# One value tile per attention step, transposes behind the last routed chunk, and a routed norm ahead of its sums, in a two-block transformer kernel

## The chip, the cores and the metric

One core of a Trainium2 chip runs the whole program in one launch. The metric is the device time of that launch in microseconds (us), as the median of several runs. Beside it stands one execution taken by the hardware profiler, whose span runs from the first to the last instruction of the engines.

## What is computed

The input is 2 sequences of 1024 image tokens and 128 text tokens, 64 features wide (1152 tokens each, 9 tiles of 128). In the reference, cut to what matters here:

```
h = tok(x); h = concat(h, txt(ids))          # stages a, b
h = h + attn0(layernorm(h))                  # stage c, softmax over the query axis
h = h + routed_ffn(layernorm(h))             # stage d, 2 layers of 128, 64 groups with a routed matrix each
q, k, v = heads of layernorm(h)              # stage e, 8 heads
h = h + relu(concat(sigmoid(8 * q k^T) v) @ Wo)
h = h + moe(layernorm(h))                    # stage f, 8 experts, top 2
```

All of it is in float32. A layernorm has no scale and no shift. In stage e, sigmoid(8 s) is computed as (1 + tanh(4 s)) / 2: the ones give a sum of the values over all tokens, which is added once for each head, and the rest is matmuls with the tanh tiles.

## The kernel before, in words

The order of the work on every engine is written out by hand. Each engine has its own stream of instructions, and counting semaphores join them: `then_inc` at the producer, `wait_ge` at the consumer. An instruction that waits holds everything behind it on its engine.

**Layernorm.** `norm_step` (from L372) has five steps on VectorE: 0 sum over features (L379), 1 centre (L382), 2 square (L386), 3 sum of squares and variance (L389, L391), then GpSimd raises to the power -0.5 (`rstd`, L332), then 4, VectorE multiplies and writes the result twice side by side (L398, into `xs`). TensorE transposes the tiles in groups (L434) and ScalarE, in some cases VectorE, copies them into `x_t` (L446, L1268).

**Stage c** has 18 steps, one for each key tile of each sequence: scores (L670), a maximum on VectorE (L1189), the exponential on ScalarE (L1499), the reciprocal of its sum (L1163) and the scaling of the value tile (L1170) on VectorE, and matmuls with the values (`c_pv`, L717). The routed norm of sequence 0 is spread over the last of these steps on VectorE. `transposes_pe(pe, "d", 0)` follows in TensorE's order behind the next to last step but one. `c_add` (L1179) adds the result to `h`.

**Stage d.** `d_input` (L761) makes the first hidden layer with a relu on ScalarE (L1512). Then 16 chunks follow, in the order sequence 0 layer 0, sequence 0 layer 1, sequence 1 layer 0, sequence 1 layer 1, four chunks of 288 tokens each. A chunk is 4 shared matmuls (L784) and 32 routed ones (L788) on TensorE into PSUM bank n % 4, `d_sum` (L1217) on VectorE, and a relu on ScalarE (L1519). Chunk n waits for the sum of chunk n - 4. The norm of sequence 1 is spread over the first four sums by `D_NORM`; its transposes stand behind chunks 5 and 6 (`D_TR_AT`), and the input layer of sequence 1 behind chunk 6 (`D_IN_AT`). `d_output` (L799) projects back, for tiles 0 to 8 after chunk 8 and for tiles 9 to 14 and 15 to 17 at the end, and `d_add` (L1227) adds it to `h`. GpSimd adds the output bias to `h` ahead of that (`d_bias_out`, L341); it waits for step 1 of the norm alone, and stands on GpSimd right behind `rstd`. The norm of stage e has parts for tiles 0 to 8, 9 to 14 and 15 to 17; part 0 is spread over the sums from chunk 9 on, and parts 1 and 2 follow the last two `d_add`.

**Stage e.** There are 6 windows (2 sequences, 3 chunks of 384 queries) of 4 head pairs, each of 9 key tiles: 36 steps a window, 216 in all. A step is 8 matmul instructions of `scores` (L862) into one of two pairs of banks (2, 3 and 4, 5), one tanh on ScalarE (L1540) and 8 matmul instructions of `pv` (L881) into the accumulators, banks 0, 1 in even and 6, 7 in odd windows (`acc_banks`); the two banks of the other parity are free for everything else (`side_banks`). TensorE issues `scores(n + 2)` and then `pv(n)`. `unit` (L825) makes the query side of one head pair, copied by VectorE (L1256). `values(t)` (L834) makes the 8 heads' values of token tile t in two banks; ScalarE copies the even tiles of sequence 0 (L1531) and VectorE the others (L1262).

Before the first step TensorE waits for all of stage d, transposes tiles 0 to 8, and makes unit 0 and all 9 value tiles of sequence 0, with three pairs of banks in turn (`V_PAIR`). `late_values` puts the transposes of tiles 9 to 17 at steps 1 and 2 of window 0 and the 9 value tiles of sequence 1 at the steps of `V_AT`. `UNIT_AT` has the steps at which units are made. `sum_tokens` (L1280), `value_sum` (L842) and L1284 make the sum of the values. A dummy activation (L1527) loads ScalarE's table for gelu and tanh.

The order of the work at the start of stage e on TensorE is:

```python
            for t in range(J):
                if t >= 3:
                    values_read(t - 3)
                values(t, V_PAIR[t % 3])
            values_read(7)
            scores(0)
            values_read(8)
            scores(1)
            value_sum(0, side_banks(0)[0])
```

Stage f for the chunk of queries of one window runs beside the steps of the next window (`mixture`), and for the last one behind them.

Of the kernel before, what the change touches and what calls it, by code (L numbers as in the profile page):

```python
# [33 lines left out]
J = JI + 1  # L34
# [19 lines left out]
BANK = 512  # L54
# [40 lines left out]
def program(nc, x_stack, w_stack, w_plain, w_factors, w_late, gamma_t, w_br, w_poly, ids, turns, route, w_route, out):  # L95
    with ExitStack() as ctx:
# [138 lines left out]
        D_NORM = ((0, 1), (2, 3), (), (4,))  # L235
        D_TR_AT, D_IN_AT = {5: (3, 4), 6: (5,)}, 6
# [83 lines left out]
        def _(pool):  # L320
# [157 lines left out]
        def _(pe):  # L478
# [326 lines left out]
            for n in range(NDS):  # L805
# [7 lines left out]
                if n == D_OUT_AT:  # L813
                    d_output(0)
            d_output(1)
# [30 lines left out]
            def values_read(t):  # L846

                pe.wait_ge(s(("e_v_even", "e_v_odd")[t % 2]), t // 2 + 1)
# [94 lines left out]
            for t in range(J):  # L943
                if t >= 3:
                    values_read(t - 3)
                values(t, V_PAIR[t % 3])
            values_read(7)
            scores(0)
            values_read(8)
            scores(1)  # L950
            value_sum(0, side_banks(0)[0])

            def late_values(i):

                X, Y = side_banks(0)
                if i == 1:
                    pe.wait_ge(s("e_xn"), 3)
                    pe.wait_ge(s("e_vs_copied"), 1)
                    transpose_group(pe, "e", 3)
                    transpose_group(pe, "e", 4)  # L960
                if i == 2:
                    transpose_group(pe, "e", 5)
                if i in V_AT:
                    t = J + V_AT.index(i)
                    pe.wait_ge(s("e_g"), sum(v < i for v in UNIT_AT) + 1)
                    if t > J:
                        pe.wait_ge(s("e_v_late"), t - J)
                    values(t, (X, Y))
# [27 lines left out]
            def before_unit(k, i):  # L996

                f = k - 1
                if k == 0:
                    if i == UNIT_AT[0]:  # L1000
                        pe.wait_ge(s("e_xt"), 6)
                    elif i == UNIT_AT[3]:
# [12 lines left out]
            for n in range(STEPS):  # L1015
# [8 lines left out]
                u = k * PAIRS + UNIT_AT.index(i) + 1 if i in UNIT_AT else UNITS  # L1024
# [27 lines left out]
        def _(dve):  # L1052
# [157 lines left out]
            c_add(1)  # L1210

# [18 lines left out]
            for n in range(NDS):  # L1230
                d_sum(n)
                if n == 0:
                    dve.wait_ge(s("h2"), 2)
# [136 lines left out]

            copy_unit(0)
# [8 lines left out]
            for m in range(PAIRS):  # L1380
                if m == PAIRS - 1:
                    copy_value_sum(1, side_banks(0)[0])
                copy_unit(m + 1)
                if m == 0:
                    sum_tokens(1)
                if m < PAIRS - 1:
                    for t in range(J + 3 * m, J + 3 * m + 3):
                        copy_values(t, side_banks(0), s("e_v_late"))
# [36 lines left out]
        def _(act):  # L1425
# [64 lines left out]
            for n, (b, j) in enumerate(CSTEP):  # L1490
# [14 lines left out]
                if n == 7:  # L1505
                    copy_c_values(1, 1, 5)
            transposes_act(act, "d", 0)
# [19 lines left out]
            act.activation(small[:, 8:9], stat[:, 3, 0:1], ACT.Gelu).then_inc(s("f_table"), 1)  # L1527
            for t in range(0, J, 2):
                o = V_PAIR[t % 3][0] * BANK
# [25 lines left out]
            for n in range(STEPS):  # L1555
                weights(n)
# [97 lines left out]
```

## Time and profile before

| what | value |
|---|---|
| median of 3 runs | 489.95 us |
| the 3 runs | 489.95, 488.07, 490.42 us |
| the profiled execution | 488.15 us |
| its span | 486.0 us |
| mean granted TensorE clock over the span | 0.974 |

The page splits the span by engine, in 40 slices, and by groups of instructions. Two other views are used below. The timeline lists instructions in order of time, merged where the same kind follows: start, duration, engine, line, operation, out and in, count, and in square brackets the idle time in front with what ended it. The view by stretches has for each stretch of time the busy time of each engine, with the count of instructions in brackets, then the granted TensorE clock (1.00 is full), the busy share of the DMA engines, and GB/s. Ends of matmuls are modelled, so that the durations of neighbours overlap; the spacing of their starts is what they cost. In the name of a queue, engine or operation of the profile, PE is TensorE, PEld its weight load, DVE VectorE, ACT ScalarE and POOL GpSimd.

### The profile page before, as it was taken

To read this page: it belongs to the slowest core of one execution; us is meant where nothing else is said; L and a number is where in the kernel's file an instruction comes from. 1 tells how busy PE (TensorE), PEld (TensorE's weight loads), DVE (VectorE), ACT (ScalarE), POOL (GpSimd) and SP (SyncE) were. 2 spreads that over 40 slices of the span, in tenths; PEclk is the share of its full clock that TensorE was granted. 3 is DMA by queue.
4 is the path that set the end of the run, shared out by engine and by line. 5 is a ranking of instruction groups with operands and counts; after the bars stand their busy time and mean duration, and the time that the engine had idled before them with its cause. 6 is when DMAs were issued, how large, how long until landed. Compare 5 with 4: busy or idle time off the path is not lost.

```text
span 486.0 us, 16283 instructions
## 1 busy us (share of the span) xinstructions
PE 447.4 (92%) x7230; PEld 279.0 (57%) x7230; DVE 202.5 (42%) x418; ACT 245.3 (50%) x357; POOL 49.6 (10%) x49
## 2 busy tenths in 40 slices
PE   5999697797969999999999999999999999999962
PEld 2445475675845555646765676556654766567632
DVE  3676856853664322123242306122612233231556
ACT  2223453433235555656656575557565665566540
POOL 2001300201110000013001300031001300130010
PEclk9999899999969999999999999999999999999996
DMA  7933333300010000000000000000000000000000
GB/s 275 319 109 104 105 101 101 101 14 1 3 48 1 3 1 1 2 3 1 1 11 1 1 4 9 3 1 1 3 9 2 3 1 11 2 1 1 11 1 9
DMA packets 14725, 16.84 MB, mean 35 GB/s; under 512 B 4098, under 2 KB 12866, under 8 KB 14658
## 3 DMA queue, kind: packets, MB, share of 16 engines
q1 hardware_dynamic: 14594, 15.82, 10.4%
q8 instruction: 57, 0.93, 0.8%
q14 instruction: 10, 0.08, 0.1%
q0 software_dynamic: 64, 0.00, 0.0%
HBM read 15.22 MB, written 0.59 MB: 33 GB/s over the span
## 4 chain that ended last, share of the span: by engine, by line
PE 77%; issue 9%; DVE 8%; POOL 2%; ACT 2%; DMA 1%; ACTq 0%; SPq 0%; DVEq 0%; POOLq 0%
PE ps L862 26%; PE ps L881 25%; PE ps L535 3%; PE ps L519 2%; PE ps L670 2%; PE ps L834 2%; PE ps L717 2%; PE ps L434 2%; PE ps L825 2%; PE ps L788 2%; PE ps L931 1%; POOL stat L332 1%; PE ps L918 1%; DVE small L1189 1%; DVE xs L398 1%
## 5 line engine op out<-in xcount | busy, mean ns | idle before, releaser
L1540 ACT ACTIVATE big<-ps 128x768 f32<-128x768 f32 x216 | 175.0, 811 | 120.8 <-PE ps L862 119.5
L862 PE MATMUL ps<-big,x_t 64*64 64x384 f32 x1728 | 187.0, 485 | 0.2 <-DVE mid L1262 0.2
L881 PE MATMUL ps<-big,mid 64*64 64x384 f32 x1728 | 185.7, 482 | 0.0
L881 PEld LDWEIGHTS ps<-big,mid 64*64 64x64 f32 x1728 | 82.2, 133 | 57.1 <-issue 22.4
L862 PEld LDWEIGHTS ps<-big,x_t 64*64 64x64 f32 x1728 | 76.8, 133 | 41.9 <-issue 13.7
L332 POOL TENSOR_TENSOR stat<-stat 128x3 f32<-128x3 f32 (+2 forms) x13 | 16.3, 1256 | 383.0 <-DVE stat L391 383.0
L1256 DVE COPY big<-ps 128x384 f32<-128x384 f32 x24 | 13.4, 557 | 93.2 <-PE ps L825 93.2
L1499 ACT ACTIVATE mid<-ps,small 128x1152 f32<-128x1152 f32 (+7 forms) x18 | 16.0, 890 | 20.5 <-DVE small L1189 18.3
L368 POOL TENSOR_TENSOR big<-small,big 128x24 f32<-128x24 f32 x5 | 20.8, 4165 | 28.4 <-DVE big L1315 28.4
L670 PE MATMUL ps<-front,x_t 64*64 64x512 f32 (+6 forms) x160 | 17.2, 495 | 6.0 <-ACT mid L1499 5.3
L1079 DVE TENSOR_TENSOR front<-ps,mid 128x1024 f32<-128x1024 f32 x16 | 19.5, 1221 | 6.3 <-PE ps L519 6.3
L717 PE MATMUL ps<-mid 64*64 64x64 f32 x816 | 18.7, 225 | 3.5 <-DVE mid L1170 1.7
L1369 DVE TENSOR_REDUCE raw<-big 128x64 f32<-128x576 f32 x18 | 20.8, 1154 | 0.6
L717 PEld LDWEIGHTS ps<-mid 64*64 64x64 f32 x816 | 17.6, 137 | 6.0 <-issue 3.4
L1353 DVE TENSOR_TENSOR big<-ps,big 128x512 f32<-128x512 f32 x18 | 12.4, 690 | 17.7 <-PE ps L931 17.7
L788 PEld LDWEIGHTS ps<-mid,big 128*64 128x64 f32 x512 | 18.0, 138 | 2.8
L535 PE MATMUL ps<-front,big 64*64 64x512 f32 x128 | 18.3, 599 | 1.4 <-DVE front L1079 1.4
L1189 DVE TENSOR_REDUCE small<-ps 128x1 f32<-128x1152 f32 (+7 forms) x18 | 16.9, 936 | 5.3 <-PE ps L676 4.4
L398 DVE TENSOR_TENSOR xs<-tmp,stat 128x384 f32<-128x384 f32 (+2 forms) x13 | 14.2, 1097 | 9.6 <-POOL stat L332 9.6
L519 PE MATMUL ps<-front 64*64 64x512 f32 x128 | 17.7, 590 | 0.4 <-DVE front L1059 0.4
L1262 DVE COPY mid<-ps 128x512 f32<-128x512 f32 x13 | 9.0, 690 | 21.9 <-PE ps L834 21.9
L931 PEld LDWEIGHTS ps<-raw,big 64*64 64x64 f32 x576 | 14.0, 148 | 7.1 <-ACT big L1553 3.5
(155 smaller groups left out, 401.1 us busy)
## 6 DMA issues: line engine op xcount, KB each, us to landing
big<-w_route SPq DMA_DIRECT2D x64, 128.0 KB, 2.1
mid<-gamma_t SPq DMA_DIRECT2D x8, 512.0 KB, 7.4
big<-w_factors SPq DMA_DIRECT2D x1, 576.0 KB, 11.3
out<-raw SPq DMA_DIRECT2D x6, 96.0 KB, 1.8
front<-x_stack SPq DMA_DIRECT2D x2, 256.0 KB, 3.8
big<-w_stack SPq DMA_DIRECT2D x1, 292.0 KB, 2.9
plain<-w_plain SPq DMA_DIRECT2D x1, 288.0 KB, 10.3
big<-w_late SPq DMA_DIRECT2D x1, 256.0 KB, 3.1
```

Source lines behind the costliest of these rows:

```text
L332: pool.tensor_tensor(stat[:, 2, t], stat[:, 1, t], stat[:, 3, t], ALU.pow).then_inc(s(st + "_rstd"), 1)
L368: pool.tensor_tensor(gate[1][:, t, :], base_e.unsqueeze(2).broadcast_to([P, KT, ME]), gate[0][:, t, :], ALU.pow).then_inc(s("f_exp"), 1)
L519: m = pe.matmul(ps[k * D:(k + 1) * D, o:o + BANK], ka[r * D:(r + 1) * D, b, j * P + k * D:j * P + (k + 1) * D], qa[r * D:(r + 1) * D, b, : ...
L535: m = pe.matmul(ps[k * D:(k + 1) * D, o:o + BANK], va[r * D:(r + 1) * D, b, j, :], pa[n % RA][r * D:(r + 1) * D, k * BANK:(k + 1) * BANK], ...
L670: pe.matmul(ps[k * D:(k + 1) * D, o + c0:o + c1], x, gc[b][r * D:(r + 1) * D, c0:c1], start=True, stop=False, skip_group_check=True)
L717: m = pe.matmul(ps[k * D:(k + 1) * D, o:o + D], pc[n % RC][r * D:(r + 1) * D, q * P + k * D:q * P + (k + 1) * D], vs[n % RC][r * D:(r + 1) ...
L788: m = pe.matmul(ps[k * D:(k + 1) * D, d0 + g * GT:d0 + (g + 1) * GT], wr[:, c * DG + g, l, k * D:(k + 1) * D], hid[l][:, o + g * GT:o + (g ...
L862: m = pe.matmul(ps[k * D:(k + 1) * D, o:o + CH], x, g_ring[u % GR][hd * D:(hd + 1) * D, :], start=True, stop=True)
L881: m = pe.matmul(ps[hd * D:(hd + 1) * D, o:o + CH], v, pe_ring[r * D:(r + 1) * D, n % RING, hd, :], start=first, stop=last, skip_group_chec ...
L1189: dve.reduce_max(small[:, n % 2:n % 2 + 1], ps[:, o:o + w], AX_X, negate=True).then_inc(s("c_max"), 1)
L1369: dve.reduce_sum(h[:, n, :], parts[i].rearrange("p e d -> p d e"), AX_X).then_inc(s("h5"), 1)
L1540: act.activation(pe_ring[:, n % RING, :, :], ps[:, o:o + 2 * BANK].rearrange("p (h t) -> p h t", h=2)[:, :, 0:CH], ACT.Tanh, scale=0.5 * f ...
```

## The change

On VectorE, steps 0 to 3 of the routed norm of sequence 1 come right behind `c_add(1)`, before the first `d_sum`; step 4 follows `d_sum(1)`. Its transposes come behind chunks 3 and 4, and the input layer of sequence 1 behind chunk 5. The add of the output bias on GpSimd waits for the end of the norm (step 4) and no longer for its step 1, in both sequences. The gelu table is loaded behind the last exponential of stage c.

On TensorE, the transposes of tiles 0 to 8 for stage e come behind chunk 15, ahead of the last two `d_output`. Stage e then begins with unit 0, `scores(0)`, `scores(1)`, values 0 (in the accumulator banks) and values 1, and the steps start; values 2 to 8 follow one each behind steps 0 to 4, 6 and 7, with unit 1 behind step 5. Each value tile waits for the copy of the one before. The transposes of tiles 9 to 17 are at steps 8 and 9, the first sum of values at step 10, and values 9 to 17 at steps 11 to 13, 17 to 19 and 26 to 28. Parts 1 and 2 of the norm of stage e run on VectorE between the copies of the value tiles. ScalarE copies value tiles 0, 2, 4 and 6 behind the tanh of steps 0, 1, 3 and 5, and VectorE copies 1, 3, 5, 7 and 8.

```diff
-        D_NORM = ((0, 1), (2, 3), (), (4,))
-        D_TR_AT, D_IN_AT = {5: (3, 4), 6: (5,)}, 6
+        D_NORM = ((), (4,))
+        D_TR_AT, D_IN_AT = {3: (3, 4), 4: (5,)}, 5
...
-        V_PAIR = ((0, 1), (2, 3), (4, 5))
         UNIT_AT = (3, 12, 21, 31)
+        UNIT_AT_0 = (5, 14, 23, 32)
+        V_EARLY_AT = (0, 1, 2, 3, 4, 6, 7)
         F_SECOND_AT = (23, 25, 27)
-        V_AT = (5, 7, 9, 14, 16, 18, 23, 25, 27)
+        V_AT = (11, 12, 13, 17, 18, 19, 26, 27, 28)
...
-                pool.wait_ge(s("norm_xc"), nth("d", b))
+                pool.wait_ge(s("d_xn"), b + 1)
...
+            pe.wait_ge(s("d_z"), NDS)
+            pe.wait_ge(s("h3"), 1)
+            pe.wait_ge(s("e_xn"), 1)
+            for g in range(3):
+                transpose_group(pe, "e", g)
             d_output(1)
             d_output(2)
...
-            pe.wait_ge(s("e_xn"), 1)
-            pe.wait_ge(s("h3"), 3)
-            for g in range(3):
-                transpose_group(pe, "e", g)
             pe.wait_ge(s("merged"), 2)
             pe.wait_ge(s("e_xt"), 3)
             unit(0, (6, 7))
-            for t in range(J):
-                if t >= 3:
-                    values_read(t - 3)
-                values(t, V_PAIR[t % 3])
-            values_read(7)
             scores(0)
-            values_read(8)
+            pe.wait_ge(s("h3"), 3)
             scores(1)
-            value_sum(0, side_banks(0)[0])
+            values(0, acc_banks(0))
+            values(1, side_banks(0))
 
             def late_values(i):
 
                 X, Y = side_banks(0)
-                if i == 1:
+                if i in V_EARLY_AT:
+                    t = 2 + V_EARLY_AT.index(i)
+                    values_read(t - 1)
+                    if i > UNIT_AT_0[0]:
+                        pe.wait_ge(s("e_g"), 2)
+                    values(t, (X, Y))
+                if i == 8:
+                    values_read(J - 1)
                     pe.wait_ge(s("e_xn"), 3)
-                    pe.wait_ge(s("e_vs_copied"), 1)
                     transpose_group(pe, "e", 3)
                     transpose_group(pe, "e", 4)
-                if i == 2:
+                if i == 9:
                     transpose_group(pe, "e", 5)
+                if i == 10:
+                    pe.wait_ge(s("e_xt"), 6)
+                    value_sum(0, X)
...
             c_scale_v(NCS - 1)
             c_add(1)
+            dve.wait_ge(s("h2"), 2)
+            for i in range(4):
+                norm_step(dve, "d", 1, i)
...
             d_add(1)
-            dve.wait_ge(s("h3"), 2)
-            norm_first(dve, "e", 1)
             d_add(2)
-            dve.wait_ge(s("h3"), 3)
-            norm_first(dve, "e", 2)
...
             copy_unit(0)
-            sum_tokens(0)
-            for t in range(1, J, 2):
-                copy_values(t, V_PAIR[t % 3], s("e_v_odd"))
-            copy_value_sum(0, side_banks(0)[0])
+            copy_early(1)
+            dve.wait_ge(s("h3"), 3)
+            norm_first(dve, "e", 1)
+            copy_early(3)
+            norm_first(dve, "e", 2)
+            copy_early(5)
+            copy_unit(1)
             norm_second(dve, "e", 1)
+            copy_early(7)
+            copy_early(8)
             norm_second(dve, "e", 2)
             for g in range(3, 6):
                 copy_transposed(g)
+            sum_tokens(0)
+            copy_value_sum(0, side_banks(0)[0])
+            sum_tokens(1)
...
+            act.activation(small[:, 8:9], stat[:, 3, 0:1], ACT.Gelu).then_inc(s("f_table"), 1)
             transposes_act(act, "d", 0)
...
             for n in range(STEPS):
                 weights(n)
+                if n == 0:
+                    copy_even(0, acc_banks(0))
+                if n in (1, 3, 5):
+                    copy_even(n + 1, side_banks(0))
```

`copy_early(t)` is `copy_values(t, side_banks(0), s("e_v_odd"))`, and `copy_even` is the copy of L1531. The parts left out give the units of window 0 their new steps and the waits that go with them.

## Rows read from the trace of the kernel before

**Rows 1.** The page: busy time of the engines, the tanh, and the unit copy.

```profile
PE 447.4 (92%) x7230; PEld 279.0 (57%) x7230; DVE 202.5 (42%) x418; ACT 245.3 (50%) x357; POOL 49.6 (10%) x49
...
L1540 ACT ACTIVATE big<-ps 128x768 f32<-128x768 f32 x216 | 175.0, 811 | 120.8 <-PE ps L862 119.5
...
L1256 DVE COPY big<-ps 128x384 f32<-128x384 f32 x24 | 13.4, 557 | 93.2 <-PE ps L825 93.2
```

**Rows 2.** View by stretches, the second window of stage e.

```profile
201.00:253.00 52.00, 52.00 (x753) 33.00 (x749) 16.43 (x39) 31.59 (x42) 5.89 (x5) 1.00 0.02 4
```

**Rows 3.** View by stretches: granted clock between stages d and e.

```profile
135.50:138.70 3.20, 0.00 (x0) 0.00 (x0) 2.99 (x8) 0.00 (x0) 0.30 (x1) 0.67 0.00 0
...
142.40:145.00 2.60, 2.60 (x32) 1.68 (x28) 2.41 (x3) 1.15 (x3) 0.00 (x0) 0.50 0.00 0
```

**Rows 4.** GpSimd's timeline, end of stage c.

```profile
92.46 1.40 POOL L341 TENSOR_TENSOR raw<-raw,plain 128x576 f32<-128x576 f32 x1
```

**Rows 5.** VectorE's timeline: two norms' last steps, and the end of stage c.

```profile
92.53 2.55 DVE L398 TENSOR_TENSOR xs<-tmp,stat 128x1152 f32<-128x1152 f32 x1 [0.97 <-POOL stat L332]
...
95.64 0.26 DVE L1170 TENSOR_SCALAR mid<-front,small 128x64 f32<-128x64 f32 x1
...
131.90 1.36 DVE L398 TENSOR_TENSOR xs<-tmp,stat 128x1152 f32<-128x1152 f32 x1 [1.37 <-POOL stat L332]
```

**Rows 6.** ScalarE's timeline: first copy of the routed transposes, and the table load.

```profile
98.17 0.59 ACT L446 COPY x_t<-ps 128x512 f32<-128x512 f32 x1 [1.34 <-PE ps L434]
...
141.48 1.28 ACT L1527 ACT_TABLE_LOAD   x1
142.78 0.20 ACT L1527 ACTIVATE small<-stat 128x1 f32<-128x1 f32 x1
```

**Rows 7.** VectorE's and GpSimd's timeline in stage d.

```profile
100.04 1.42 DVE L1179 TENSOR_TENSOR raw<-ps,raw 128x512 f32<-128x512 f32 x2 [2.72 <-PE ps L717]
...
104.52 0.74 DVE L379 TENSOR_REDUCE stat<-raw 128x9 f32<-128x576 f32 x1
...
108.15 1.81 POOL L332 TENSOR_TENSOR stat<-stat 128x9 f32<-128x9 f32 x1 [14.30 <-DVE stat L391]
```

**Rows 8.** TensorE's timeline in stage d: chunks, transposes, input layer.

```profile
106.74 0.71 PE L784 MATMUL ps<-mid,plain 128*64 128x288 f32 x4
...
108.15 0.71 PE L784 MATMUL ps<-mid,plain 128*64 128x288 f32 x4
...
112.60 1.09 PE L434 MATMUL ps<-plain,xs 128*128 128x128 f32 x8 [1.41 <-DVE xs L398]
...
116.42 0.88 PE L761 MATMUL ps<-x_t,w_cd 64*64 64x384 f32 x8 [0.93 <-ACT x_t L446]
...
120.29 0.69 PE L784 MATMUL ps<-mid,plain 128*64 128x288 f32 x4
```

**Rows 9.** TensorE's timeline from stage d into stage e.

```profile
134.16 1.27 PE L799 MATMUL ps<-plain,mid 128*64 128x64 f32 x36 [1.29 <-ACT mid L1519]
138.73 2.15 PE L434 MATMUL ps<-plain,xs 128*128 128x128 f32 x9 [3.31 <-DVE raw L1227]
141.61 0.92 PE L825 MATMUL ps<-x_t,raw 64*64 64x192 f32 x8 [0.72 <-ACT x_t L446]
142.27 6.50 PE L834 MATMUL ps<-raw,x_t 64*64 64x256 f32 x72
148.97 1.51 PE L862 MATMUL ps<-big,x_t 64*64 64x384 f32 x14 [0.20 <-DVE mid L1262]
```

**Rows 10.** TensorE's timeline, steps of window 0 with a value tile; the window's last step.

```profile
159.21 0.82 PE L862 MATMUL ps<-big,x_t 64*64 64x384 f32 x8
...
160.50 0.61 PE L834 MATMUL ps<-raw,x_t 64*64 64x256 f32 x8
160.93 0.82 PE L862 MATMUL ps<-big,x_t 64*64 64x384 f32 x8
...
203.80 0.89 PE L881 MATMUL ps<-big,mid 64*64 64x384 f32 x8
```

More of the change, by code:

```diff
@@ L846, in values_read @@
             def values_read(t):
-                pe.wait_ge(s(("e_v_even", "e_v_odd")[t % 2]), t // 2 + 1)
+                if t == J - 1:
+                    pe.wait_ge(s("e_v_odd"), J // 2 + 1)
+                else:
+                    pe.wait_ge(s(("e_v_even", "e_v_odd")[t % 2]), t // 2 + 1)
             def scores(n):
@@ L942, in _ @@
             unit(0, (6, 7))
-            for t in range(J):
-                if t >= 3:
-                    values_read(t - 3)
-                values(t, V_PAIR[t % 3])
-            values_read(7)
             scores(0)
-            values_read(8)
+            pe.wait_ge(s("h3"), 3)
             scores(1)
-            value_sum(0, side_banks(0)[0])
+            values(0, acc_banks(0))
+            values(1, side_banks(0))
             def late_values(i):
                 X, Y = side_banks(0)
-                if i == 1:
+                if i in V_EARLY_AT:
[6 more added lines that the diff above has]
+                    values_read(J - 1)
                     pe.wait_ge(s("e_xn"), 3)
-                    pe.wait_ge(s("e_vs_copied"), 1)
                     transpose_group(pe, "e", 3)
                     transpose_group(pe, "e", 4)
-                if i == 2:
+                if i == 9:
                     transpose_group(pe, "e", 5)
+                if i == 10:
+                    pe.wait_ge(s("e_xt"), 6)
+                    value_sum(0, X)
                 if i in V_AT:
                     t = J + V_AT.index(i)
-                    pe.wait_ge(s("e_g"), sum(v < i for v in UNIT_AT) + 1)
+                    pe.wait_ge(s("e_g"), sum(v < i for v in UNIT_AT_0) + 1)
                     if t > J:
                         pe.wait_ge(s("e_v_late"), t - J)
+                    else:
+                        pe.wait_ge(s("e_vs_copied"), 1)
                     values(t, (X, Y))
@@ L999, in before_unit @@
                 if k == 0:
-                    if i == UNIT_AT[0]:
-                        pe.wait_ge(s("e_xt"), 6)
-                    elif i == UNIT_AT[3]:
+                    if i == UNIT_AT_0[0]:
+                        values_read(2 + V_EARLY_AT.index(UNIT_AT_0[0] - 1))
+                    elif i == UNIT_AT_0[3]:
                         pe.wait_ge(s("e_vs_copied"), 2)
@@ L1023, in _ @@
                     mixture(k - 1, i)
[L1024 removed]
+                at = UNIT_AT if k else UNIT_AT_0
+                u = k * PAIRS + at.index(i) + 1 if i in at else UNITS
                 if u < UNITS:
@@ L1379, in _ @@
                 copy_transposed(g)
-            for m in range(PAIRS):
-                if m == PAIRS - 1:
-                    copy_value_sum(1, side_banks(0)[0])
[L1383 to L1388, printed above, removed]
+            sum_tokens(0)
+            copy_value_sum(0, side_banks(0)[0])
+            sum_tokens(1)
+            for m in range(PAIRS - 1):
+                for t in range(J + 3 * m, J + 3 * m + 3):
+                    copy_values(t, side_banks(0), s("e_v_late"))
+                if m == PAIRS - 2:
+                    copy_value_sum(1, side_banks(0)[0])
+                copy_unit(m + 2)
             for f in range(K - 1):
@@ L1526, in _, with copy_even @@
                 copy_group(act, "e", g)
-            act.activation(small[:, 8:9], stat[:, 3, 0:1], ACT.Gelu).then_inc(s("f_table"), 1)
-            for t in range(0, J, 2):
-                o = V_PAIR[t % 3][0] * BANK
+            def copy_even(t, banks):
+                o = banks[0] * BANK
                 act.wait_ge(s("e_v"), t + 1)
```

4 lines of the change are left out of this document (2 added, 2 removed).

## The prediction

> **What bounds the kernel now.** I read the page first: TensorE is busy 92% of the span, and the tanh on ScalarE idles in front of most of its 216 instructions [rows 1]. Then the view by stretches: in a later window of the attention TensorE is busy for 52.00 of 52.00 us at full clock [rows 2]. I read five such windows, 201 to 461 us, and they look alike, so whatever ends earlier in front of them ends the kernel earlier by as much. The change edits nothing in them. Next the chain of waits, which left TensorE three times around the change; there I took each engine's timeline. The reader should see three things.
>
> First, the last step of the routed norm of sequence 0 (L398) takes 2.55 us, while the same shape alone takes 1.36 [rows 5]. GpSimd's add of the output bias (L341) started 0.07 us ahead of the slow one and ran for 1.40 [rows 4, 5]. Second, in stage d TensorE stands for 1.41 us before the transposes of sequence 1 and for 0.93 before its input layer [rows 8]. Third, between the stages it stands for 1.29, 3.31 and 0.72 us [rows 9], and its granted clock goes from full to 0.50, the 1.2 GHz level, where it is still while the value tiles run with TensorE busy throughout [rows 3]. The 72 matmul instructions of values take 6.50 us to issue and drain [rows 9], where 8 of them cost 0.43 at full clock (160.50 to 160.93) [rows 10], or 3.87 for all.
>
> **The change, part 1: bias add behind the norm.** L398 loses its neighbour and takes 1.36 in place of 2.55: 1.19 us. It is on the path: behind it on VectorE stand the last maxima and the scaling at 95.64 [rows 5], for which TensorE waits. The add itself now runs beside those, 93.9 to 95.3. No row shows such a neighbour for L1170, which reads one tensor of SBUF. The bounds: nothing, or a wait to the end of the add, which is 1.40 less the 0.6 in which VectorE does the maximum and reciprocal ahead of it, so 0.8. I take nothing, since L398 as the slowed row reads two tensors of SBUF, and keep 0.8 for the range. The same move in sequence 1 counts in part 3. `d_add` waits for the add as well, but it is done some 10 us ahead.
>
> The Trainium skill ("SBUF — State Buffer", section "Who interferes with whom") says that a VectorE instruction with two SBUF inputs and a GpSimd instruction that reads SBUF exclude each other; the 2.55 against 1.36 agrees. The same section says that a scaling by `tensor_scalar` can run in a mode that uses both ports and then excludes GpSimd too. By the first sentence L1170 costs nothing, by the second up to 0.8; that is a rival below.
>
> **Part 2: the table load** moves from 141.48, where it stood beside TensorE's unit and values, to behind the last exponential. It costs 1.28 and 0.20, and ScalarE was idle for 1.34 there [rows 6]. So the first copy comes 0.14 late. Net of parts 1 and 2: 1.05.
>
> **Part 3: stage d.** `c_add(1)` ends at 101.46 (100.04 and 1.42). Steps 0 to 3 of the norm took 104.52 to 108.15 with one chunk's sum between them [rows 7], some 3.3 without it. Now they start at 101.5, so GpSimd starts at 104.8, takes 1.81, and L398 runs 106.65 to 108.0, alone now. Chunk 3 ends at 108.15 [rows 8]. So the transposes behind it find their data, and the 1.41 are gone, with 0.1 to spare. Queued behind the norm on VectorE: the sum of chunk 0 comes at 104.7, 0.6 late, and that of chunk 2 at 108.1, 1.1 late. TensorE needs them only for the chunks 4 later (108.15 and on) or, through the relu, for layer 1: chunk 4 needs chunk 0, chunk 6 needs chunk 2. With chunks 1.41 apart (106.74 to 108.15) [rows 8] both are early enough. Behind chunk 5 the copy of group 5 has had a chunk's time, so the 0.93 go. The wait of the third input matmuls for ScalarE stays as it was. Sum 2.34; some 0.1 of issue goes with them: 2.4. The bounds: 1.3, if L398 is slowed as before; 2.8, if all idle time there but the last wait goes.
>
> **Part 4: into stage e.** TensorE's new order behind chunk 15: the transposes start as soon as the last sum is read, at about 134.1, where `d_output` starts now [rows 9]. 9 of them cost 1.2 at full clock (1.09 for 8) [rows 8], the 36 of `d_output` 1.27 [rows 9]. ScalarE's copies into `x_t` (0.59 for four tiles [rows 6]) end in this time, and unit 0 starts at 136.5. It costs 0.55 to land (0.92 at half clock) [rows 9], VectorE is 0.2 late from `d_add(2)`, and the copy takes 0.56 [rows 1]: `scores(0)` at 137.8, against 148.97 now [rows 9].
>
> From there to the end of window 0, by rows 10: a step is 1.29 (159.21 to 160.50), a half of it 0.645. 38 scores and 36 pv make 47.7; 18 value tiles at 0.43, 7.7; 4 units, 1.3; 9 transposes and what surrounds them, 1.4; two sums of values, 0.8. Together 59.0. Added waits, followed step by step: step 7 needs value tile 7, which VectorE copies behind unit 1 and a 768-wide norm step, 0.3; step 8 likewise, 0.3; `value_sum(0)` at step 10 needs the sum over tokens, which comes behind the copies of the transposes, 0.5. The steps with a value tile take TensorE 1.72, and ScalarE needs 0.81 for a tanh and 0.6 for a copy, 1.4, so it keeps up; I count it at nothing. What covers ScalarE here is TensorE's own work: if the cover is gone, each of 7 tiles could cost up to the 0.6 of a copy, 4 us. End of window 0: 137.8 + 59.0 + 1.1 = 197.9. Now it is 203.80 + 0.645 = 204.4 [rows 10]. Gain 6.5. The steps of `V_AT` cost the same wherever they stand.
>
> **Sum.** 1.05 + 2.4 + 6.5 = 9.95 us. The span goes from 486.0 to 476.0, that execution from 488.15 to 478.2. It stood low among the four times shown, whose median is 489.05, so I add 0.9: 479.1. What can be told from no change is 0.5%, 2.4 us.
>
> **The rivals.**
> 1. The forecast, chance 0.60: 479.
> 2. The clock falls again. TensorE is idle for 1.2 before the transposes and 1.1 before `scores(0)`; it fell after 1.29 and then 3.31 of idle [rows 3, 9]. For: little was busy in between then as well. Against: the idle pieces are a third as long and 2.8 us of work lie between. If it stays at 0.50 for the first 10 us, these steps do half: 5 us back, 484. Chance 0.13.
> 3. The steps of the start hang on ScalarE. It must take `copy_even(t)` before the next tanh, and the copy waits for a value tile that TensorE makes behind a pv. Three of seven such places do. If each tile costs the 0.6 of a copy, 4.2 us are back: 483. For: the chain of engines is closed. Against: two pairs of score banks and a ring of four tanh tiles lie between. Chance 0.12.
> 4. L1170 waits for the bias add (part 1): 0.8 back, 479.9. Chance 0.10.
> 5. Slower: the clock stays at 0.50 deep into window 0. For: it stayed there with TensorE fully busy [rows 3]. Against: before the change it was full again soon after, and at 1.00 in rows 2. Each us of work at half clock costs one more. The 9.95 are used up after 10 us of work, 20 us of time from 137.8, near step 5; from 12.4 us of work on the kernel is measurably slower; through step 12 (21 us of work) it gives 479 + 21 = 500. Chance 0.02 for the slower side.
> 6. The edits start the steps earlier but the clock, ScalarE and copies together give most back, or the new table is loaded a second time before the first tanh (1.28) with them: within 2.4 us of 489. Chance 0.03.
>
> **How the numbers follow.** Faster by more than 0.5%: cases 1 to 4, 0.95. Same: 0.03. Slower: 0.02. The low end: part 3 at 2.8, no added waits (1.1), a run as low as the profiled one (0.9): 479.1 - 0.4 - 1.1 - 0.9 = 476.7, and a little for the clock at the end of stage c: 476.3. The high end takes in rivals 2 and 3: 484.
>
> **What would show it.** In the profile after: L398 at 1.36 in both sequences; TensorE's idle before L434 in stage d under 0.3; 24 and 12 of L799 behind 9 of L434 at full clock; `scores(0)` some 14 us earlier than 148.97 (3.5 of parts 1 to 3, 11.2 of part 4); 1.72 between steps that hold a value tile; window 0 ending near 194.5. Wrong it would be with a granted clock of 0.50 in the first steps, with ScalarE ending TensorE's idle time there, or with L1170 longer than 0.26.

## The result, and the profile after

The kernel with the change took 483.88 us as the median of 4 runs (483.33 to 485.81), against 489.01 before (488.04 to 490.42, 4 runs). The ratio is 0.990, with a 95% interval of 0.9859 to 0.9941. It is faster by 5.1 us, where the forecast said 10. Six more runs of it gave a ratio of 0.9865 (0.9809 to 0.9922). The profiled execution took 485.81 us, with a span of 483.8, and is among the slow ones of the ten runs. Their times go with the mean granted clock: 0.970 or 0.971 in the four from 485.6 to 486.3, 0.974 to 0.978 in the four from 483.3 to 484.1, 0.985 in 480.29 and 0.987 in 479.47.

Lines of the code moved by one or more: L398 is now L399, L1170 is L1183, L1179 is L1192, L1217 is L1233, L862 and L881 are L871 and L890, L834 is L840.

VectorE's timeline after, end of stage c and start of stage d, answers to [rows 5]; GpSimd's to [rows 4]:

```profile
95.98 1.36 DVE L399 TENSOR_TENSOR xs<-tmp,stat 128x1152 f32<-128x1152 f32 x1 [0.97 <-POOL stat L333]
...
97.91 0.95 DVE L1183 TENSOR_SCALAR mid<-front,small 128x64 f32<-128x64 f32 x1
...
112.04 1.35 DVE L399 TENSOR_TENSOR xs<-tmp,stat 128x1152 f32<-128x1152 f32 x1
```

```profile
97.42 1.40 POOL L342 TENSOR_TENSOR raw<-raw,plain 128x576 f32<-128x576 f32 x1 [1.47 <-DVE xs L399]
```

The two long norm steps are at 1.36 and 1.35, as forecast. But the scaling L1183, 0.25 us elsewhere, now takes 0.95: it started at 97.91 inside the bias add, which runs to 98.82. ScalarE's timeline after answers to [rows 6]:

```profile
99.23 0.47 ACT L1516 ACTIVATE mid<-ps,small 128x256 f32<-128x256 f32 x1 [0.72 <-DVE small L1202]
99.61 0.19 ACT L1516 ACTIVATION_READ_ACCUMULATOR mid<-ps,small 128x1 f32 x1
99.82 1.28 ACT L1524 ACT_TABLE_LOAD   x1
101.11 0.20 ACT L1524 ACTIVATE small<-stat 128x1 f32<-128x1 f32 x1
101.22 1.40 ACT L447 COPY x_t<-ps 128x512 f32<-128x512 f32 x3
```

The copies start at 101.22, and TensorE's timeline after shows who waits for them; it answers to [rows 8, 9]:

```profile
98.92 0.69 PE L718 MATMUL ps<-mid 64*64 64x64 f32 x32 [2.16 <-DVE mid L1183]
99.55 1.34 PE L435 MATMUL ps<-plain,xs 128*128 128x128 f32 x8
101.84 0.47 PE L435 MATMUL ps<-plain,xs 128*128 128x128 f32 x1 [0.95 <-ACT x_t L447]
102.24 1.35 PE L718 MATMUL ps<-mid 64*64 64x64 f32 x40
103.37 2.77 PE L762 MATMUL ps<-x_t,w_cd 64*64 64x384 f32 x12
106.91 1.23 PE L785 MATMUL ps<-mid,plain 128*64 128x288 f32 x4 [0.77 <-ACT mid L1530]
...
109.57 1.15 PE L785 MATMUL ps<-mid,plain 128*64 128x288 f32 x4
...
114.39 1.09 PE L435 MATMUL ps<-plain,xs 128*128 128x128 f32 x8
...
137.83 1.20 PE L435 MATMUL ps<-plain,xs 128*128 128x128 f32 x9 [1.18 <-DVE mid L1233]
138.96 1.27 PE L800 MATMUL ps<-plain,mid 128*64 128x64 f32 x36
140.16 0.56 PE L831 MATMUL ps<-x_t,raw 64*64 64x192 f32 x8
141.40 1.52 PE L871 MATMUL ps<-big,x_t 64*64 64x384 f32 x16 [0.68 <-DVE big L1265]
```

Two gaps of 2.16 and 0.95 us stand where gaps of 0.75 and 1.68 with four matmuls between them stood before:

```profile
93.94 0.33 PE L717 MATMUL ps<-mid 64*64 64x64 f32 x4 [0.75 <-issue]
95.95 1.14 PE L717 MATMUL ps<-mid 64*64 64x64 f32 x32 [1.68 <-DVE mid L1170]
97.02 2.21 PE L434 MATMUL ps<-plain,xs 128*128 128x128 f32 x9
```

The first chunks are 2.66 us apart (106.91 to 109.57), against 1.41 in [rows 8]. The new order into stage e runs as planned, without a stall between the transposes and unit 0. The view by stretches, with the granted clock as the third number from the end, after:

```profile
100.50:110.40 9.90, 8.17 (x95) 4.86 (x95) 5.03 (x8) 3.74 (x9) 1.81 (x1) 0.50 0.01 2
111.00:119.00 8.00, 8.00 (x179) 6.80 (x179) 3.13 (x6) 2.89 (x7) 1.41 (x1) 1.00 0.01 2
137.83:145.00 7.17, 6.49 (x105) 4.27 (x109) 2.50 (x5) 3.78 (x8) 0.00 (x0) 1.00 0.25 81
```

The clock is at 1.00 through the start of stage e, where [rows 3] had 0.50 and 0.67. It is at 0.50 for 10 us across the start of stage d. Read in steps of 0.25 us, the low stretches are, in this execution, 55.9 to 62.7, 86.6 to 90.0 and 100.3 to 110.5, and before 54.7 to 58.1, 95.6 to 99.0 and 136.6 to 146.8 (both have more behind 470, in the tail). The prediction says of before that the clock fell after the idle times of 1.29 and 3.31 us; it fell at 136.6, 1.2 us into the second.

From here on four marks divide a profiled execution: the start of GpSimd's power for the routed norm of sequence 0 (90.68 before), the start of chunk 0 (102.49), the start of chunk 15 (131.27), and the end of window 0 (204.44), worked out as the start of its last 8 `pv` matmuls and 0.645. The stretches between them are called c, d and e.

| execution | time | first mark | c | d | e | rest |
|---|---|---|---|---|---|---|
| before | 488.15 | 90.68 | 11.81 | 28.78 | 73.17 | 281.6 |
| forecast | 478.2 | 90.68 | 10.76 | 26.4 | 66.7 | 281.6 |
| after | 485.81 | 94.14 | 12.77 | 28.15 | 67.16 | 281.6 |

### The profile page after: what moved, and what is told of

Read it like the earlier page. It is cut to its first block, busy times and chain, and to the rows that moved or that the text cites. A ratio compares the mean times of both kernels' runs of the same rounds, so it can differ in the third digit from the quotient of the medians.

```text
span 483.8 us, 16286 instructions
## 1 busy us (share of the span) xinstructions
PE 449.4 (93%) x7230; PEld 286.2 (59%) x7230; DVE 202.1 (42%) x419; ACT 244.2 (50%) x356; POOL 49.7 (10%) x49
## 4 chain that ended last, share of the span: by engine, by line
PE 78%; issue 9%; DVE 7%; ACT 2%; POOL 2%; DMA 1%; ACTq 0%; SPq 0%; DVEq 0%; POOLq 0%
PE ps L871 26%; PE ps L890 25%; PE ps L789 3%; PE ps L536 3%; PE ps L671 2%; PE ps L520 2%; PE ps L718 2%; PE ps L785 2%; PE ps L840 2%; PE ps L940 1%; PE ps L831 1%; PE ps L435 1%; DVE small L1202 1%; PE ps L927 1%; POOL stat L333 1%
## 5 line engine op out<-in xcount | busy, mean ns | idle before, releaser
L871 PE MATMUL ps<-big,x_t 64*64 64x384 f32 x1728 | 188.4, 485 | 0.7 <-DVE big L1265 0.7
L890 PE MATMUL ps<-big,mid 64*64 64x384 f32 x1728 | 187.2, 482 | 0.5 <-DVE mid L1271 0.5
L890 PEld LDWEIGHTS ps<-big,mid 64*64 64x64 f32 x1728 | 84.7, 133 | 55.6 <-issue 17.6
L871 PEld LDWEIGHTS ps<-big,x_t 64*64 64x64 f32 x1728 | 79.2, 133 | 38.5 <-issue 9.0
L718 PE MATMUL ps<-mid 64*64 64x64 f32 x816 | 20.1, 239 | 2.9 <-DVE mid L1183 2.2
L718 PEld LDWEIGHTS ps<-mid 64*64 64x64 f32 x816 | 19.2, 149 | 5.7 <-issue 2.7
L789 PE MATMUL ps<-mid,big 128*64 128x36 f32 x512 | 18.1, 229 | 0.0
## 6 DMA issues: line engine op xcount, KB each, us to landing
plain<-w_plain SPq DMA_DIRECT2D x1, 288.0 KB, 10.2
```

Of the source, the lines that this page charges most:

```text
L718: m = pe.matmul(ps[k * D:(k + 1) * D, o:o + D], pc[n % RC][r * D:(r + 1) * D, q * P + k * D:q * P + (k + 1) * D], vs[n % RC][r * D:(r + 1) ...
L789: m = pe.matmul(ps[k * D:(k + 1) * D, d0 + g * GT:d0 + (g + 1) * GT], wr[:, c * DG + g, l, k * D:(k + 1) * D], hid[l][:, o + g * GT:o + (g ...
L871: m = pe.matmul(ps[k * D:(k + 1) * D, o:o + CH], x, g_ring[u % GR][hd * D:(hd + 1) * D, :], start=True, stop=True)
L890: m = pe.matmul(ps[hd * D:(hd + 1) * D, o:o + CH], v, pe_ring[r * D:(r + 1) * D, n % RING, hd, :], start=first, stop=last, skip_group_chec ...
```

## The experiments

All were timed in 5 rounds against runs of before on the same chip, except the last four, which are single profiled executions. Ratios are to before.

**after_again: the change once more.**

> The changed kernel once more. Theory 1 (the clock's low stretches fall differently from one execution to the next, and the profiled execution of after had 3.4 us more of them ahead of the change than the one of before): time 483 to 484.5 us, and in the profile the low stretches ahead of 95 us lie elsewhere or add up to another length than 6.8 + 3.4 us. Theory 2 (the change itself causes them): the same stretches at the same places, 56 to 63, 87 to 90 and 100 to 110 us. Either way the wait of the scaling L1183 for GpSimd's bias add must be there again, 0.95 us against 0.25.

Measured: 484.48 us, ratio 0.9865 (0.9809 to 0.9922), six runs from 479.47 to 486.27. The profile has the same stretches within 0.15 us, and c, d, e at 12.77, 28.05, 67.17. L1183 has 0.95 again. That is the sign of theory 2, but a second profile alone does not tell chance from the change; the last four executions were made for that. The two fastest of these runs, 479.47 and 480.29, have mean clocks of 0.987 and 0.985, so I estimate 12 and 14 us at 0.50 in the whole of each (0.013 and 0.015 of the span, twice), where the profiled execution had 20.4 ahead of the tail and more in it. So the three stretches do not all come in every execution.

**c_undone: the bias add and the table load as before, the rest of the change kept.**

```diff
-                pool.wait_ge(s("d_xn"), b + 1)
+                pool.wait_ge(s("norm_xc"), nth("d", b))
...
-            act.activation(small[:, 8:9], stat[:, 3, 0:1], ACT.Gelu).then_inc(s("f_table"), 1)
             transposes_act(act, "d", 0)
...
             for g in range(3):
                 copy_group(act, "e", g)
+            act.activation(small[:, 8:9], stat[:, 3, 0:1], ACT.Gelu).then_inc(s("f_table"), 1)
```

> After, with the bias add back at its old wait and the table load back at the start of stage e. Theory A (the move of the bias add gained 1.2 at L399 and lost 0.7 at L1183, the table load about 0.1 to 0.5): 0 to 0.5 us slower than after, and L399 at 2.55 in both sequences, so stage d loses up to 1.2 more: 1 to 1.7 us slower than after in all. Theory C (the late copies of the routed transposes behind the table load bring the long low stretch of 10 us across the start of stage d): this kernel has a short one of 3.4 us there, and is 1 to 2 us faster than after.

Measured: 481.54 us, ratio 0.9838 (0.9795 to 0.9881). c is 11.81, as before; d is 27.66, with the transposes waiting for the slowed norm; the low stretch is 100.1 to 103.5 in place of 100.3 to 110.5. Theory C's sign: taking back parts that were forecast to gain 1.05 us in stage c, and more in stage d, made the median 2.3 lower, though the intervals of the two ratios overlap. TensorE's gap ahead of the last values but two is even longer here than in the change, but no second one follows it:

```profile
99.41 0.69 PE L718 MATMUL ps<-mid 64*64 64x64 f32 x32 [2.65 <-DVE mid L1183]
```

**e_only: before, with part 4 alone** (c_undone, and `D_NORM`, `D_TR_AT`, `D_IN_AT` and the norm's place back as well).

> Before, with the start of stage e of the change alone (transposes behind chunk 15, one value tile per step). By the profile of after the stretch from the start of chunk 15 to the end of window 0 went from 73.2 to 67.2 us. If that is a property of the new order and not of where a low stretch fell, this kernel is 6 us faster than before (483), that is, as fast as after, and parts 1 to 3 are worth nothing in sum. If the low stretch only moves (another comes in stage e), 3 us or less.

Measured: 483.84 us, ratio 0.9898 (0.9844 to 0.9951). c and d are those of before (11.77, 28.78), e is 67.2. No low stretch lies between 99.3 and 468: none came back in stage e. The gain of 6 us comes with the order, but not all of it is fewer waits. All six profiles with the old order of stage e have a low stretch there (10.2 us in before, d_only and bias_only, 6.8 in before_look2, before_look3 and before_warm), and none of the twelve with the new order has one. In before, and then here over the start of stage e:

```profile
136.60:146.80 10.20, 7.34 (x61) 5.38 (x65) 6.58 (x14) 4.00 (x7) 2.17 (x2) 0.50 0.17 55
```

```profile
131.08:145.00 13.92, 12.06 (x203) 7.71 (x203) 8.04 (x16) 7.65 (x13) 1.92 (x2) 1.00 0.13 43
```

With 3.4 us less at 0.50, e is 72.11 in before_look2 against 73.17 in before. At that rate the 10.2 us cost 3.2, so I estimate that about half of the 6 us is the clock; no profile of the old order at full clock shows it.

**bias_late_tab: both of the new costs in stage c removed.** The bias add of sequence 0 comes behind the last scaling of stage c (18 of them), and the table load is back in front of stage e.

```diff
-                pool.wait_ge(s("d_xn"), b + 1)
+                if b == 0:
+                    pool.wait_ge(s("c_vs"), B * J)
+                else:
+                    pool.wait_ge(s("d_xn"), b + 1)
```

and the table load as in c_undone.

> After, with the bias add of sequence 0 behind the last scaling of stage c, and the table load back at the start of stage e. L399 at 1.36 and L1183 at 0.25 both. Theory A: 0.7 us faster than after by L1183, and up to 0.5 more by the table: 482.3 to 483.2. Theory C (table load brings the long low stretch): up to 2 us more, 481. Against both: the table load of 1.28 now stands in front of the first tanh, if ScalarE is late there, 0.3 back.

Measured: 477.96 us, ratio 0.9766 (0.9725 to 0.9806): faster than either theory said. c is 9.46, d 26.50, e 67.2, and the only low stretch ahead of 460 us is at 55.0 to 58.4. The span is 475.0; the forecast had 476.0. TensorE's and ScalarE's timelines of this kernel at the end of stage c:

```profile
94.71 0.69 PE L721 MATMUL ps<-mid 64*64 64x64 f32 x32 [1.31 <-DVE mid L1186]
95.33 1.09 PE L438 MATMUL ps<-plain,xs 128*128 128x128 f32 x8
96.66 0.33 PE L438 MATMUL ps<-plain,xs 128*128 128x128 f32 x1 [0.24 <-ACT x_t L450]
```

```profile
95.39 0.19 ACT L1519 ACTIVATION_READ_ACCUMULATOR mid<-ps,small 128x1 f32 x1
96.03 1.27 ACT L450 COPY x_t<-ps 128x512 f32<-128x512 f32 x3 [0.44 <-PE ps L438]
...
131.31 1.28 ACT L1547 ACT_TABLE_LOAD   x1
132.60 0.20 ACT L1547 ACTIVATE small<-stat 128x1 f32<-128x1 f32 x1
133.86 0.81 ACT L1560 ACTIVATE big<-ps 128x768 f32<-128x768 f32 x1 [1.06 <-PE ps L874]
```

The gaps of TensorE are 1.31 and 0.24. ScalarE's idle time before the copies is 0.44, not 1.34 as in [rows 6], and the table load before stage e costs nothing: 1.06 us of idle are left behind it.

**tab_back: the table load alone back.** The bias add is as in the change.

> After, with the table load alone back at the start of stage e. Theory A (the table load only delays the last copy of the routed transposes, 0.95 us of TensorE idle in the profile of after): 0.5 to 1 us faster than after, 483, and the low clock stretch at 100 us stays 10 us long. Theory C (the gap that it makes, on top of the one behind L1183, is what keeps the clock low for 10 us): the stretch at 100 us is 3.4 us or gone, and the time 480 to 481.5.

Measured: 480.56 us, ratio 0.9839 (0.9806 to 0.9873), as theory C has it. c is 11.29, d 26.50. The low stretch is 96.1 to 99.5. VectorE's timeline has the slow scaling, and TensorE's the gap that it leaves:

```profile
94.50 0.95 DVE L1183 TENSOR_SCALAR mid<-front,small 128x64 f32<-128x64 f32 x1
```

```profile
95.51 0.69 PE L718 MATMUL ps<-mid 64*64 64x64 f32 x32 [1.74 <-DVE mid L1183]
```

**bias_late: the bias add alone moved.** The table load is early, as in the change.

> After, with the bias add of sequence 0 alone moved behind the last scaling, table load left early. L1183 at 0.25 again. If the 0.7 us at L1183 is all (theory A): 483.2. If the wait of 2.2 us of TensorE that it lengthens is what lets the clock fall (theory C): no long stretch at 100 us, 479 to 480.5. Together with tab_back this says which of the two gaps the clock hangs on.

Measured: 479.19 us, ratio 0.981 (0.9783 to 0.9837), theory C again. c is 10.41, d 26.50. No low stretch at 100. The scaling is at 0.25, and what is left is the wait for the copies behind the table load:

```profile
97.57 0.33 PE L438 MATMUL ps<-plain,xs 128*128 128x128 f32 x1 [1.19 <-ACT x_t L450]
```

With both kernels at full clock there, the table load costs 10.41 - 9.46 = 0.95 us.

**after_warm: the change, with unused matmuls in the first gap.** Ahead of the last values but two of stage c, 12 matmuls go into banks 4 and 5; nothing reads their results.

```diff
+                if n == NCS - 2:
+                    pe.wait_ge(s("c_text"), 2)
+                    filler(3, 4, gc[1])
                 if n >= 1:
                     c_pv(n - 1)
```

> After, with 12 matmuls of 384 columns more (1.9 us of work at full clock, results unused) in TensorE's idle time of 2.2 us ahead of the last values of stage c; L1183 still at 0.95 and the table load early. Theory C (low clock is what ate the gain): the stretch at 100 to 110 us is gone and the time 2.5 to 4.5 us below after, 479.5 to 481.5. Theory A (only the two direct waits count): no change, or slower by up to 0.5.

Measured: 482.77 us, ratio 0.9865 (0.9836 to 0.9894). That misses the 479.5 to 481.5 of theory C, and it is the ratio of after_again: the times do not show it to be faster than the change. The marks do, in one profile against four of the change. In the profile the stretch is at full clock, where the change had 0.50:

```profile
100.50:110.40 9.90, 7.63 (x174) 5.73 (x173) 5.90 (x11) 4.63 (x10) 1.81 (x1) 1.00 0.01 2
```

c is 11.13 and d 26.50: against 12.77 and 28.15 the low clock cost 1.64 and 1.65 us, 3.3 together. The two profiled executions took 482.93 and 485.81 us, 2.9 apart, as the first mark is 0.25 later here. The scaling is still slow: 11.13 - 10.41 (bias_late) = 0.72 us is its price. The early stretches, 56.3 to 63.1 and 87.0 to 90.4, are there in both.

**after_warm2: the same, and 12 more unused matmuls behind the second scores of stage c.**

```diff
+                if n == 2:
+                    for _ in range(6):
+                        for k in range(2):
+                            pe.matmul(ps[k * D:(k + 1) * D, 5 * BANK:5 * BANK + CH], x_t[0:D, k * D:(k + 1) * D],
+                                      gc[0][0:D, 0:CH], start=True, stop=True)
                 if n >= 2:
                     pe.wait_ge(s("c_exp"), n - 1)
```

> after_warm with 12 unused matmuls of 384 columns more, in TensorE's idle time behind the second scores of stage c (51 to 54.7 us). Theory 3 (the low stretches at 56 to 63 and 87 to 90 us, both in code that the change leaves alone, are the rest of what is missing): both gone or down to one of 3.4, time 479 to 480.5 and runs closer together. If the median stays at 482.8, those stretches are not what is missing.

Measured: 480.13 us, ratio 0.9803 (0.9763 to 0.9844). Of the early stretches one is left, 84.4 to 87.8, and the first mark is at 91.98 and not at 94.39. That is the sign of theory 3: most of what was still missing against the forecast of 479.1 lay in those stretches, though the intervals of this ratio and that of after_warm still touch.

**before_warm: before, with the same matmuls at that place.**

> Before, with the same 12 unused matmuls in the same idle time alone. Theory 3: the low stretch at 55 to 58 us is gone, 1 to 1.7 us faster than before, 486.8 to 487.5 (a later one may come instead), and the slow half of the runs of before (490 to 494) is gone too. If before has the same spread with it, the spread has another cause.

Measured: 487.67 us, ratio 0.9968 (0.9929 to 1.0006), so no difference that is clear, where 1 to 1.7 us were expected, and its 12 runs spread from 485.7 to 494.1, as wide as those of before. In the profile the stretch at 55 is gone and others lie at 84.4 to 87.8, 98.0 to 101.4 and 139.0 to 145.8. The unused matmuls moved the low stretches and did not remove them.

**d_only: before, with the edits of stage d alone.**

> Before, with stage d of the change alone (norm of sequence 1 ahead of the sums, transposes behind chunks 3 and 4), bias add where it was. L398 is slowed to 2.55 in both sequences, so the transposes wait about 1.1 us behind chunk 3. Forecast of this step with that bound: 1.3 us faster, 487.2. If the early sums or copies are late instead, 488.5 or above.

Measured: 488.70 us, ratio 0.9979 (0.9951 to 1.0006), not clear by the time and short of the 487.2 expected. The marks are clear: d goes from 28.78 to 27.31, a gain of 1.47 against 1.3 expected. VectorE and TensorE:

```profile
107.44 2.55 DVE L398 TENSOR_TENSOR xs<-tmp,stat 128x1152 f32<-128x1152 f32 x1 [0.51 <-POOL stat L332]
```

```profile
110.05 1.09 PE L434 MATMUL ps<-plain,xs 128*128 128x128 f32 x8 [0.78 <-DVE xs L398]
```

**bias_only: before, with the bias add alone moved, as in bias_late.**

> Before, with the bias add alone moved: behind the last scaling in sequence 0, behind the norm in sequence 1. L398 at 1.36 in both, L1170 at 0.26. By the waits: 1.19 in stage c and 1.19 in stage d (there TensorE waited 1.41 for it), 2.4 us, 486.1. If in stage c the clock stays up as well, because TensorE waits 1.2 us less, up to 1.5 more: 484.6.

Measured: 485.76 us, ratio 0.9935 (0.9899 to 0.997), between the two forecasts. d goes to 27.59, by 1.19 us. c goes to 9.45, by 2.36 us: 1.19 by the shorter norm step, and the other 1.17 go with a clock that stays up (no low stretch between 58.2 and 133.3; before had one from 95.6 to 99.0).

**best_warm: bias_late_tab with unused matmuls in two gaps**, those of after_warm2 at the second scores, and 12 into banks 6 and 7 ahead of the last second layer (`second_layer(f, 0, (6, 7))`).

> bias_late_tab with unused matmuls in two more idle times of TensorE: 12 of 384 columns behind the second scores of stage c (3.6 us idle there), and 12 ahead of the last second layer (2.8 us idle). If a low stretch costs half of TensorE's work in it, the one at 55 to 58.4 us costs up to 1.5 us and the one at 464.6 up to 0.9: 475.5 to 477.5, against 478.0 of bias_late_tab. If the clock falls all the same: 478.

Measured: 476.76 us, ratio 0.9756 (0.9729 to 0.9783), the fastest kernel here. Its profile has no low stretch ahead of 470.6 us. The stretch at 55 us in bias_late_tab and then here:

```profile
55.20:58.20 3.00, 2.77 (x20) 1.02 (x14) 2.67 (x5) 1.31 (x2) 2.94 (x3) 0.50 0.28 91
```

```profile
55.00:58.40 3.40, 2.36 (x25) 0.91 (x23) 3.07 (x5) 1.70 (x4) 3.31 (x3) 1.00 0.40 116
```

Its interval overlaps that of bias_late_tab, so the 1.2 us between their medians are not shown by the times alone.

**after_look3, after_look4, before_look2, before_look3: are the early stretches chance?** Both kernels run unchanged.

> The changed kernel, one more profiled execution. If the low stretches at 56 to 63 and 87 to 90 us come by chance, some execution of after lacks them, or has 3.4 us at 55, as before has, and is 2 to 4 us shorter; they should then go with a first stage that starts 0.3 us late. If they belong to this program, all four profiled executions of after have them.

> The changed kernel, a second further execution, with the same expectations: by chance, 480 to 486 us and stretches that differ; by program, 485.8 to 486.3 us and the same three stretches.

> The kernel before, one more profiled execution. By chance: may have 6.8 us at 55 to 62 in some execution, at 490 us or more. By program: 3.4 us at 55, 3.4 at 96 and 10.2 at 137 again, 488.1.

> The kernel before, a second further execution, with the same expectations: by chance 488 to 494 us with stretches that differ, by program 488.1 us and the same stretches.

Measured: 485.85, 485.62, 489.95 and 489.95 us. The two executions of before have the early stretches of after: 55.5 to 62.3 and 86.2 to 89.6, and the first mark at 94.00. The first of them, and below it after, in the same view:

```profile
56.00:62.00 6.00, 5.47 (x63) 3.45 (x61) 3.30 (x6) 2.18 (x4) 2.31 (x3) 0.50 0.32 94
86.50:89.50 3.00, 3.00 (x74) 2.21 (x78) 2.54 (x7) 1.22 (x3) 0.00 (x0) 0.50 0.35 98
```

```profile
56.00:62.00 6.00, 4.97 (x59) 3.33 (x61) 3.32 (x5) 2.08 (x4) 2.20 (x3) 0.50 0.32 94
86.90:89.90 3.00, 3.00 (x82) 2.62 (x76) 2.38 (x7) 1.75 (x3) 0.00 (x0) 0.50 0.35 93
```

So they come with either program. (These two also have later ones, 99.8 to 103.2 and 140.8 to 147.6.) The four profiled executions of after all have them, and of three of before two do. The late start, which I had tied to them, is there too: the first scores of stage c start at 48.86 to 49.07 in the four of after and at 48.97 and 49.04 in before_look2 and before_look3, against 48.54 in the first profile of before. But d_only starts latest of all, at 49.20, and has 3.4 us alone. So the tie holds for these seven executions and not for every one, and no run here changes the start and nothing else.

## Why the forecast was half right

The direction held, and so did the terms of stages d and e at full clock; the size of the whole did not. The step that failed is stage c into stage d. The sum has no term for TensorE's clock there and gives no reason for leaving it out, it puts the scaling's wait at nothing, and it puts the table load at 0.14. In the profile these three cost 3.3, 0.7 and 0.95 us. Against an execution of before with the same early stretches (before_look2, span 487.8; after, 483.8) the change is worth 4.0 us. By the marks that is 1.0 lost in c, 0.6 gained in d, 5.0 gained in e (72.11 to 67.16), and 0.6 lost ahead of and behind them (the first mark is 0.14 later, the rest 0.44 longer). Against the first profile of before the early stretches hid 3.5 us (first mark 90.68 and 94.14) and the medians of many runs mix both.

**Part 1, the norm step alone on its port.** Its own term held: 2.55 to 1.36 in both sequences, and bias_only shows 1.19 in d by it. What failed is "I take nothing, since L398 as the slowed row reads two tensors of SBUF": L1183 was held for 0.70 us by the add, close to the bound of 0.8. The price on the path is 0.72 (after_warm against bias_late). The Trainium skill ("SBUF — State Buffer", section "Who interferes with whom") says that a scaling in SBUF may hold both ports and then excludes GpSimd; the trace agrees with that sentence (0.95 against 0.25, inside L342). The rival with this mechanism had chance 0.10; the wait came, at the size it gave, together with two costs that it did not have.

**Part 2, the table load.** The step "ScalarE was idle for 1.34 there, so the first copy comes 0.14 late" was mis-sized: 0.95. The 1.34 were idle time of a slower neighbour. TensorE's matmuls ran at 0.50 of the clock there, in the low stretch from 95.6 to 99.0. From the start of the last values but two to the first copy it took 2.22 us (95.95 to 98.17), and at full clock in bias_late_tab 1.32 (94.71 to 96.03). The difference of 0.90 is the difference between 1.34 and 0.44 of idle time. Into 0.44 us the 1.48 do not fit. The cover was lent by the low clock. The other place had real cover: 1.06 us were left even behind the load.

**Part 3, stage d.** At full clock d is 26.50 (tab_back, bias_late, bias_late_tab, after_warm), a gain of 2.28 where I had 2.4; d_only gives 1.47 with the slowed norm, and bias_only 1.19 for the norm alone. In the change it gained 0.63, because its first 3.6 us ran at 0.50.

**The clock.** This is the step that cost most. The end of stage c and the start of stage d stand in the sum as if at full clock; the prediction names the clock at the end of stage c only as a possible gain of 0.4 us at the low end of the range. I had the low clock as a rival between stages d and e, where it did not fall in any profile of the new order (in after the gaps there are 1.18 and 0.68 us, with 2.9 us of work between). It fell one stage earlier, behind gaps of 2.16 and 0.95 us, in all four profiles of the change, and the price there is 1.64 + 1.65 = 3.3 us by the profile of after_warm, which fills the first gap and changes nothing else. In the kernels with one of the two gaps the long stretch did not come: tab_back (0.20 and 1.74) and c_undone (2.65) have 3.4 us, bias_late (0.22 and 1.02, then 1.19) none. These are one profile each, and which stretch an execution gets is partly chance, as after_again shows. In before the same place had a short stretch, and the forecast should have asked of each gap that it shortened or lengthened what the clock does behind it, and not only at the place where before had its longest.

**Part 4, into stage e.** 67.16 against 66.7: gain 6.0 where I had 6.5. The waits for value tiles 7 and 8 and for the sum over tokens were there, 0.8 us in all where the prediction had 1.1:

```profile
156.67 0.88 PE L890 MATMUL ps<-big,mid 64*64 64x384 f32 x8 [0.26 <-DVE mid L1271]
...
158.88 0.88 PE L890 MATMUL ps<-big,mid 64*64 64x384 f32 x8 [0.26 <-DVE mid L1271]
...
164.22 0.57 PE L848 MATMUL ps<-small,raw 64*64 64x1 f32 x14 [0.28 <-DVE small L1289]
```

The prediction has part of the clock's share in this gain, as it sets the 72 instructions of values at 3.87 us for 6.50. The rival that the steps hang on ScalarE is out: steps with a value tile are 1.72 apart.

```profile
145.32 0.83 PE L871 MATMUL ps<-big,x_t 64*64 64x384 f32 x8
...
147.04 0.82 PE L871 MATMUL ps<-big,x_t 64*64 64x384 f32 x8
```

**The sum.** Forecast 9.95. c came out 2.0 short of its forecast (12.77 for 10.76), d 1.75, e 0.46: 4.2 us in all. Of these 3.3 are the clock, 0.7 the scaling, 0.8 the table load beyond what I counted, 0.5 part 4, 0.1 the rest of d. Against these 5.4 stand 1.2 in c: without both new costs and at full clock it is 9.46 (bias_late_tab), where the forecast without them is 10.62 (11.81 less 1.19), because the forecast took over a c of before with the short low stretch in it. These are sums of profiled executions, which have the early stretches on top; between the medians, 483.88 and the forecast 479.1, lie 4.8 us. With the two costs taken out the span is 475.0.

What stays open is what sets the early stretches. The first 90 us are the same instructions in all kernels here but after_warm2, before_warm and best_warm. Of the 15 profiles of those kernels 8 have the stretches of 6.8 and 3.4 us (four of after, before_look2, before_look3, c_undone, after_warm) and 7 have 3.4 us alone (before, e_only, d_only, bias_only, tab_back, bias_late, bias_late_tab). So kernels made from either program lie on both sides. The first low stretch starts at 55.4 to 56.3 in the eight, and at 54.7 to 55.2 in the seven, but for d_only with 56.9. Not tried: unused matmuls in all gaps of before.

## What to carry to other kernels

Before an edit is costed at nothing because an engine idles there, ask what that idle time is made of: if it is a wait for an engine that ran at half clock in that execution, the cover goes when the clock comes back. When an instruction that holds up another engine is moved, the move must be priced at its new neighbour as well as at the old. And when TensorE's gaps change, read the granted clock behind each of them in several executions: here gaps of 2.16 and 0.95 us in place of 0.75 and 1.68 went with 10.2 us at 0.50 in place of 3.4, and a single profile of each kernel would have put 3.5 us of chance on the change.

## What the runs showed of the hardware

- A VectorE scaling of 128x64 in float32 from SBUF to SBUF, with its factor one per partition, is held by a GpSimd add of two SBUF tensors: 0.95 us for 0.25. A maximum that reads PSUM beside the same add was not: 0.55 us for 384 columns in after, where the add starts inside it, and 0.54 in before, where it stands alone. The last norm step of 128x1152, held for 1.19 us by that add of 1.40, was held for 0.25 at 55.96 in before (1.60 us for 1.35), beside two adds of 128x128 of 0.99 us each.
- TensorE's granted clock stayed at 0.50 for 10.2 us with the engine busy for 8.17 of 9.90 us, and before the change between 136.6 and 146.8 with 7.34 of 10.20.
- The same program had its low stretches at different places: before had 3.4 us at 55 and a first mark of 90.68 in one execution, and 6.8 and 3.4 us and 94.00 in two others. Of 29 runs of before in one session, 13 took 487.7 to 488.4 us and 12 took 489.8 to 490.9.
